# One Perceiver layer on one core: ctx's last k tile in two contiguous halves, the LoRA weights loaded earlier, Wo's row sums at other places

## The chip, the core and the metric

The kernel runs on one core of a Trainium2 chip. The time is device time of one execution in microseconds, and a kernel's figure is the median of several. A profile is the record of one such execution; its span is what the core's own instructions cover.

## The reference

Two batches of 64 tokens, 1024 wide, go through three residual stages. All is f32 at the interface.

```python
# x (2, 64, 1024), ctx (2, 1024, 1024); layernorm without weights
x = x + fake_quant(layernorm(x), s1, z1) @ fake_quant(ctx, s2, z2)       # per batch
x = x + attention(layernorm(x), Wq, Wk, Wv, Wo)                          # causal, 32 query and 8 key heads, rotary
n = layernorm(x)
x = x + n @ (qweight * scales[:, None]).T + bias + 2 * (n @ lora_A.T) @ lora_B.T
```

fake_quant rounds to 0..255 by a scale and a zero point. qweight is int8 (1024 x 1024), lora_A is 16 x 1024, lora_B 1024 x 16.

## The kernel before, in words

The 128 rows (2 batches x 64 tokens) lie on the 128 partitions. Five engines run lists of instructions written out by hand, which meet by semaphores: a `wait_ge` holds back everything behind it on its engine. Nearly all loads are issued by SyncE (SP), on one queue, in one order: x, seven k tiles of ctx (1 MB each, both batches), the last k tile in three pieces by columns (`LAST_PIECES`: 512, 256, 256), the tables (`cst`), Wk, Wq's pieces 0 and 1, Wv, Wq's pieces 2 and 3. Then SP waits until all of ctx is quantised, because Wo goes into the memory of ctx's words (`raw`), and issues Wo's pieces 0 and 1, lora_A (`aTs`), lora_B eight times (`bTs`, 16 partitions each, 64 KB), Wo's pieces 2 and 3, qweight, bias and scales (lines 283 to 314).

**First stage.** VectorE (line 555) rounds ctx tile by tile to bytes in `ctxq`; ScalarE (`quantise_second`, line 355) takes the second batch of the last two k tiles. PE (`cross`, line 755) multiplies each k tile with the quantised x and with two parts of the zero point's rest: per k tile and column piece 6 matmuls, each behind a weight load, into one PSUM bank for each of the three pieces (`XP`). PE takes tile 6 and the pieces of tile 7 in turns. For each piece VectorE adds the residual (line 581) and sums the row into `psum`; after the second piece it adds the first two sums (line 586), and `centre` takes the mean from the rest (line 490). A few matmuls on ones (`keep_warm`, line 730) stand between.

**Second stage.** The centred rows are transposed (line 783); keys, the first half of the queries and the values follow on PE (line 789), then for each half `a` of the heads: scores (line 816), VectorE's `shift` (maximum, line 627, and difference, line 629), ScalarE's exponents (line 382), their transposes (line 827) and copies (line 387), the inverse of the sums (lines 635 to 641, 848, 391), the product with the values (line 840) and `normalise` (line 648). The second half of the queries (line 789) is put between the steps of the first half of the heads, and Wo's matmuls (`output`, line 863) between those of the second.

**Wo's row sums.** The mean for the third layernorm is had from an extra column in front of Wo, which holds each row's sum (`wo_sum`); only the output piece 0 multiplies it, and PE waits for the sums before it (lines 856 and 857). VectorE sums row blocks 0 and 1 (line 620) after the first rotation and before the first scores. ScalarE sums the others (`sum_wo`, line 397), each into its accumulator with a scratch output: block 2 ahead of the first exponents, 3 to 5 after the first inverse, 6 and 7 after the second half of the queries is copied. Blocks 2c and 2c + 1 come with Wo's piece c.

**Third stage.** PE transposes the new rows (line 873) and multiplies them with qweight, widened by GpSimd and ScalarE (lines 463, 426), and lora_A (line 957); lora_B is split by GpSimd into two parts (lines 449 to 453) ahead of lora_A's (lines 457 to 459) and of the widening.

The order on ScalarE around the sums, lines 408 to 418:

```python
sum_wo(2)
exponent(0, 0)
exponent(0, 1)
take_pT(0, 0)
take_pT(0, 1)
take_inverse(0)
for k in (3, 4, 5):
    sum_wo(k)
take_queries(1)
for k in (6, 7):
    sum_wo(k)
exponent(1, 0)
```

## Time and profile before

| | |
|---|---|
| runs | 90.36, 90.39 and 92.22 us; median 90.39 |
| the profiled execution | 90.75 us, its span 89.0 us |
| PE (matmul) busy | 72.7 us, 82% of the span |
| VectorE, ScalarE, GpSimd busy | 53.4, 33.2, 23.4 us |
| loads | 22.83 MB by DMA, on average 257 GB/s over the span |
| granted TensorE clock | full in all 40 slices |

The page and the trace give start and duration of each instruction in us from the span's start. PE is the matmuls, PEld the weight loads that run beside them, DVE is VectorE, ACT ScalarE, POOL GpSimd, SPq the issuing of DMAs on SyncE. "[1.44 <-ACT ...]" behind an instruction is the idle time of its engine before it, and what ended it. L397 is line 397.

### The profile page before, as it was taken

Reading aid. Unit: us, or ns where it says so; the run is one execution under the profiler, and the core shown is the slowest. Engines: PE = TensorE matmul, PEld = TensorE weight load, DVE = VectorE, ACT = ScalarE, POOL = GpSimd, SP = SyncE. Lnnn points to the kernel's source line nnn. Section 1 sums busy time; section 2 is a strip of 40 time slices with the busy share of each in tenths; the row PEclk is TensorE's granted clock in tenths of the full one; section 3 lists DMA queues with packets and bytes.
Section 4 is the critical chain, followed back from the end, with each engine's and each line's share of the span. In section 5 each row is a group of like instructions: output and inputs, shape, how many; then the busy total and the mean of one; then the engine's idle time right before and its main releaser. Section 6 shows DMA issues by size and latency. Waiting matters only on the chain.

```text
span 89.0 us, 1471 instructions
## 1 busy us (share of the span) xinstructions
PE 72.7 (82%) x583; PEld 46.2 (52%) x583; DVE 53.4 (60%) x116; ACT 33.2 (37%) x59; POOL 23.4 (26%) x17
## 2 busy tenths in 40 slices
PE   0039279696579999999999499999989999999950
PEld 0013047463246785446865065457557747786850
DVE  4398999966359555006398381552983146758670
ACT  2400540000392980001073756929477901470000
POOL 7990069600000000000000079939940000000000
PEclk9999999999999999999999999999999999999999
DMA  2899999999999999999999999970000000000113
GB/s 24 331 392 432 427 438 416 427 427 389 321 429 427 438 409 416 416 403 414 413 255 182 313 407 364 377 297 33 0 0 7 0 0 0 0 0 0 51 71 113
DMA packets 6519, 22.83 MB, mean 257 GB/s; under 512 B 753, under 2 KB 2929, under 8 KB 4849
## 3 DMA queue, kind: packets, MB, share of 16 engines
q1 hardware_dynamic: 6224, 22.68, 67.6%
q10 hardware_dynamic: 288, 0.07, 0.4%
q8 instruction: 4, 0.07, 0.3%
q14 instruction: 3, 0.02, 0.1%
HBM read 22.22 MB, written 0.52 MB: 256 GB/s over the span
## 4 chain that ended last, share of the span: by engine, by line
DMA 47%; PE 35%; SPq 6%; DVE 4%; ACT 3%; issue 1%
DMA raw<-wo_dram 25%; DMA raw<-ctx_dram 23%; PE bank L863 13%; PE bank L957 9%; PE bank L789 4%; SPq L287 4%; PE bank L827 2%; DVE ctxq L629 2%; DVE rmax L627 1%; SPq L289 1%; PE bank L840 1%; ACT ctxq L382 1%; ACT q L397 1%; PE bank L848 1%; PE bank L816 1%
## 5 line engine op out<-in xcount | busy, mean ns | idle before, releaser
L863 PE MATMUL bank<-raw,turned 128*128 128x512 f32 (+2 forms) x48 | 15.3, 455 | 0.0
L555 DVE TENSOR_SCALAR ctxq<-raw,sc,par 128x1024 uint8<-128x1024 f32 (+2 forms) x16 | 12.6, 831 | 4.0 <-DMA raw<-ctx_dram 4.0
L789 PE MATMUL bank<-wq,nT 128*128 128x512 f32 x32 | 14.9, 599 | 0.0
L755 PE MATMUL bank<-ctxq,shift_parts 128*64 128x256 f16 (+1 forms) x96 | 10.5, 311 | 3.6 <-ACT ctxq L355 1.7
L863 PEld LDWEIGHTS bank<-raw,turned 128*128 128x128 f32 x48 | 8.6, 190 | 4.6 <-issue 4.0
L730 PE MATMUL bank<-warmb 128*128 128x512 bf16 x18 | 6.0, 476 | 5.9 <-DVE stats L521 5.9
L449 POOL CAST bF<-bTs 128x1024 fp32r<-128x1024 f32 x1 | 1.0, 1037 | 34.7 <-DMA bTs<-bT_dram 34.7
L755 PEld LDWEIGHTS bank<-ctxq,shift_parts 128*64 128x64 f16 x96 | 5.0, 109 | 7.2 <-DVE ctxq L555 4.7
L789 PEld LDWEIGHTS bank<-wq,nT 128*128 128x128 f32 x32 | 5.7, 190 | 5.1 <-issue 5.0
L755 PE MATMUL bank<-ctxq,q1T 128*64 128x256 f16 (+1 forms) x48 | 7.6, 308 | 0.0
L355 ACT ACTIVATE ctxq<-raw,par,sc 128x256 uint8<-128x256 f32 (+2 forms) x4 | 3.1, 816 | 11.1 <-DMA raw<-ctx_dram 11.1
L447 POOL TENSOR_SCALAR x0r<-xs,rowsum 128x1024 f32<-128x1024 f32 x1 | 5.1, 5126 | 5.4 <-DVE rowsum L568 5.4
L730 PEld LDWEIGHTS bank<-warmb 128*128 128x128 bf16 x18 | 1.8, 116 | 8.5 <-issue 8.2
L463 POOL CAST qwa<-raw 128x2048 fp32r<-128x2048 int8 x3 | 5.6, 1900 | 0.0
L603 DVE TENSOR_TENSOR ctxq<-bank,rot_tab 128x512 f32<-128x512 f32 x2 | 1.4, 690 | 6.6 <-PE bank L789 6.6
L279 POOL MEMSET ctxq<- 128x2048 f32 x3 | 5.3, 1805 | 0.0
L957 PE MATMUL bank<-qwa,n_hi 128*128 128x288 f32 (+2 forms) x24 | 5.2, 333 | 0.0
L453 POOL TENSOR_TENSOR bF<-bTs,bF 32x1024 fp32r<-32x1024 f32 x2 | 5.0, 2502 | 0.2
L957 PE MATMUL bank<-qwa,n_lo 128*128 128x288 f32 (+2 forms) x24 | 4.6, 326 | 0.0
L627 DVE TENSOR_REDUCE rmax<-bank 128x8 f32<-128x512 f32 x4 | 2.7, 684 | 2.8 <-PE bank L816 2.8
L957 PEld LDWEIGHTS bank<-qwa,n_hi 128*128 128x128 f32 x24 | 3.7, 191 | 0.5 <-issue 0.3
L397 ACT ACTIVATE q<-raw 128x1024 bf16<-128x1024 f32 x3 | 3.1, 1050 | 2.1 <-DMA raw<-wo_dram 2.1
(117 smaller groups left out, 114.3 us busy)
## 6 DMA issues: line engine op xcount, KB each, us to landing
raw<-ctx_dram SPq DMA_DIRECT2D x7, 1024.0 KB, 12.2
wq<-wq_dram SPq DMA_DIRECT2D x4, 1024.0 KB, 16.9
raw<-wo_dram SPq DMA_DIRECT2D x4, 1024.0 KB, 18.8
wk<-wk_dram SPq DMA_DIRECT2D x1, 1024.0 KB, 14.4
wv<-wv_dram SPq DMA_DIRECT2D x1, 1024.0 KB, 16.4
raw<-qwT_dram SPq DMA_DIRECT2D x1, 1024.0 KB, 19.7
xs<-x_dram SPq DMA_DIRECT2D x1, 512.0 KB, 3.7
raw<-ctx_dram SPq DMA_DIRECT2D x1, 512.0 KB, 20.2
```

The lines of the kernel that those rows point to most:

```text
L279: engine.memset(words, HALF_FILL).then_inc(s_fill[c], 1)
L397: nc.scalar.activation(unused[k % 2], wo[:, k, :], ACT.Copy, accum_out=wo_sum[:, k:k + 1]).then_inc(s_ws, 1)
L447: nc.gpsimd.tensor_scalar(x0r[:, :], xs[:, :], rowsum[:, 1:2], 0.0, ALU.add, ALU.add).then_inc(s_x0r, 1)
L453: nc.gpsimd.tensor_tensor(bF[rows, :], bTs[rows, :], bF[rows, :], ALU.subtract).then_inc(s_bF, 1)
L463: nc.gpsimd.tensor_copy(*wide(piece)).then_inc(s_qwf, 1)
L555: nc.vector.tensor_scalar(to[:, cols], src[:, cols], sc[:, 1:2], par[:, Z2:Z2 + 1], ALU.mult, ALU.add).then_inc(s_u8, 1)
L627: nc.vector.tensor_reduce(top, s4, AX.X, ALU.max).then_inc(s_max, 1)
L730: nc.tensor.matmul(spare[:, 0:HALF], warmb[:, 0:P], warmb[:, :], start=True, stop=True)
L755: last = nc.tensor.matmul(XP[j][toks, 0:c1 - c0], lhsT(toks), ctxq[:, at0 + c0:at0 + c1], start=(k == 0 and n == 0), stop=(k == KT - 1 and ...
L789: last = nc.tensor.matmul(dst, nT[:, k, :], weight(k), start=(k == 0), stop=(k == KT - 1))
L863: last = nc.tensor.matmul(WOP[j][:, 0:n], cT[:, k, :], wo_row[:, k, row0:row0 + n], start=(k == 0), stop=(k == KT - 1))
L957: last = nc.tensor.matmul(FFP[j][:, 0:width], src[:, k, :], qwa[:, k, first:first + width], start=(n == 0 and k == 0), stop=(n == 1 and k ...
```

## The change

ctx's last k tile comes as a DRAM tensor of its own, `ctx_last`, in which each half of the columns (512, both batches) is contiguous in each partition, and lies so in `raw` too (`ctx_words` finds a piece there). `LAST_PIECES` has two entries, so `cross`, the residual, the quantising and the semaphores work on two pieces and two banks, and the small add of two sums goes. lora_A and lora_B are issued right after Wq's piece 0, lora_B (repeated eight times in DRAM beforehand) in one load. VectorE sums Wo's row blocks 1, 6 and 7: 1 after the first inverse sums, 6 and 7 after the last rotation; ScalarE sums 0 before the first exponents, 2 to 4 after the first inverse, 5 after the second queries. PE's waits for the sums follow.

```diff
--- before.py
+++ after.py
@@ -46,7 +46,7 @@
 
 PIECES = [(0, 2), (2, 2), (4, 4)]
 
-LAST_PIECES = [slice(0, HALF), slice(HALF, HALF + 2 * P), slice(HALF + 2 * P, E)]
+LAST_PIECES = [slice(0, HALF), slice(HALF, E)]
 OUT_PIECES = [(0, HALF // 2), (HALF // 2, HALF), (HALF + HALF // 2, HALF // 2)]
 A_COLS = 2 * LORA_R
 WO_PIECES = [(0, 2 * P), (2 * P, 4 * P), (6 * P, 2 * P)]
@@ -65,7 +65,7 @@
 S1, S2, Z1, Z2 = range(4)
 
 
-def build(nc, x, ctx_in, params, consts, wk_in, wv_in, wq_in, wo_in, qwT, aT, bT, bias, scales, out):
+def build(nc, x, ctx_in, ctx_last, params, consts, wk_in, wv_in, wq_in, wo_in, qwT, aT, bT, bias, scales, out):
     with ExitStack() as es:
         def sb(name, shape, dt):
             return es.enter_context(nc.sbuf_tensor(name, shape, dt))
@@ -163,7 +163,7 @@
 
 
         XT = [None, [bank[0], bank[6], bank[1]], [bank[2], bank[3], bank[4]]]
-        XP = [bank[2], bank[3], bank[4]]
+        XP = [bank[2], bank[3]]
         QP, KP, VP = bank[7], bank[5], bank[6]
         KTP, QTP = bank[0], [bank[1], bank[7]]
         SCO = [bank[2], bank[3], bank[4], bank[5]]
@@ -261,6 +261,12 @@
             return [(h, slice(h * HALF, (h + 1) * HALF)) for h in range(2)]
 
 
+        def ctx_words(b, k, cols):
+
+            width = cols.stop - cols.start
+            at0 = unit(b, k) * E + cols.start if k < KT - 1 else unit(0, k) * E + B * cols.start + b * width
+            return raw[:, at0:at0 + width]
+
         def ffn_out(j):
 
             at0 = A_COLS if j == 0 else 0
@@ -283,10 +289,12 @@
         def _(sp):
             sp.dma_start(xs[:, :], x).then_inc(s_x, 16)
             raw_v = raw[:, :].rearrange("p (k b n) -> p k b n", k=KT, b=B)
+            last_words = raw[:, B * (KT - 1) * E:]
             for k in range(KT - 1):
                 sp.dma_start(raw_v[:, k], ctx_in[k]).then_inc(s_ctx[k], 16)
             for j, cols in enumerate(LAST_PIECES):
-                sp.dma_start(raw_v[:, KT - 1, :, cols], ctx_in[KT - 1][:, :, cols]).then_inc(s_ctx[KT - 1 + j], 16)
+                c0, c1 = B * cols.start, B * cols.stop
+                sp.dma_start(last_words[:, c0:c1], ctx_last[:, c0:c1]).then_inc(s_ctx[KT - 1 + j], 16)
             sp.dma_start(cst[:, P:C_ALL], consts[:, P:C_ALL]).then_inc(s_tabs, 16)
             sp.dma_start(wk[:, :, :], wk_in).then_inc(s_wk, 16)
 
@@ -294,6 +302,9 @@
                 h, kk = divmod(c, 2)
                 ks = slice(4 * kk, 4 * kk + 4)
                 sp.dma_start(wq[:, h, ks, :], wq_in[c]).then_inc(s_wq[c], 16)
+                if c == 0:
+                    sp.dma_start(aTs[:, :, :], aT.rearrange("p (k n) -> p k n", k=KT)).then_inc(s_aT, 16)
+                    sp.dma_start(bTs[:, :], bT).then_inc(s_bT, 16)
                 if c == 1:
                     sp.dma_start(wv[:, :, :], wv_in).then_inc(s_wv, 16)
 
@@ -301,10 +312,6 @@
             sp.wait_ge(s_u8a, 1 + len(LAST_PIECES))
             for c in range(4):
                 sp.dma_start(wo[:, 2 * c:2 * c + 2, :], wo_in[c]).then_inc(s_wo[c], 16)
-                if c == 1:
-                    sp.dma_start(aTs[:, :, :], aT.rearrange("p (k n) -> p k n", k=KT)).then_inc(s_aT, 16)
-                    for j in range(P // LORA_R):
-                        sp.dma_start(bTs[j * LORA_R:(j + 1) * LORA_R, :], bT).then_inc(s_bT, 16)
             sp.dma_start(qw_words, qwT.rearrange("(k p) n -> p k n", p=P)).then_inc(s_qw, 16)
             sp.dma_start(bia, bias.partition_broadcast(P)).then_inc(s_bia, 16)
             sp.dma_start(scl, scales.partition_broadcast(P)).then_inc(s_scl, 16)
@@ -352,7 +359,7 @@
             def quantise_second(k, cols):
 
                 u = unit(1, k)
-                nc.scalar.activation(ctx_bytes[:, u * E:(u + 1) * E, 0][:, cols], raw[:, u * E:(u + 1) * E][:, cols],
+                nc.scalar.activation(ctx_bytes[:, u * E:(u + 1) * E, 0][:, cols], ctx_words(1, k, cols),
                                      ACT.Identity, scale=sc[:, 1:2], bias=par[:, Z2:Z2 + 1]).then_inc(s_u8a, 1)
 
             act.wait_ge(s_ctx[KT - 2], 16)
@@ -392,8 +399,8 @@
 
             def sum_wo(k):
                 act.wait_ge(s_wo[k // 2], 16)
-                if k >= 4:
-                    act.wait_ge(s_ws, k - 3)
+                if k >= 3:
+                    act.wait_ge(s_ws, k - 2)
                 nc.scalar.activation(unused[k % 2], wo[:, k, :], ACT.Copy,
                                      accum_out=wo_sum[:, k:k + 1]).then_inc(s_ws, 1)
 
@@ -405,17 +412,16 @@
                 for x in range(2):
                     nc.scalar.activation(v2[x * T:(x + 1) * T, b, :], VP[toks, 0:2 * P], ACT.Copy,
                                          scale=rs[toks, 1, 4:5]).then_inc(s_v2, 1)
-            sum_wo(2)
+            sum_wo(0)
             exponent(0, 0)
             exponent(0, 1)
             take_pT(0, 0)
             take_pT(0, 1)
             take_inverse(0)
-            for k in (3, 4, 5):
+            for k in (2, 3, 4):
                 sum_wo(k)
             take_queries(1)
-            for k in (6, 7):
-                sum_wo(k)
+            sum_wo(5)
             exponent(1, 0)
             exponent(1, 1)
             take_pT(1, 0)
@@ -445,7 +451,7 @@
                 fill(nc.gpsimd, c)
             pool.wait_ge(s_row, 1)
             nc.gpsimd.tensor_scalar(x0r[:, :], xs[:, :], rowsum[:, 1:2], 0.0, ALU.add, ALU.add).then_inc(s_x0r, 1)
-            pool.wait_ge(s_bT, 16 * (P // LORA_R))
+            pool.wait_ge(s_bT, 16)
             nc.gpsimd.tensor_copy(bF[:, :], bTs[:, :]).then_inc(s_bh, 1)
             pool.wait_ge(s_bh, 1)
             for q in (1, 3):
@@ -484,8 +490,7 @@
 
             def centre(i, src, pieces):
 
-                total = psum[:, 0, 0:1]
-                dve.wait_ge(s_psum, 1)
+                total = psum[:, i, 0:1]
                 dve.wait_ge(s_x1, pieces)
                 nc.vector.tensor_scalar(mean[:, i:i + 1], total, psum[:, i, pieces - 1:pieces], -1.0 / E,
                                         ALU.add, ALU.mult).then_inc(s_mean, 1)
@@ -548,11 +553,11 @@
             dve.wait_ge(s_cst, 16)
             nc.vector.tensor_copy(identb[:, :], ident).then_inc(s_cb, 1)
 
-            def quantise(u, cols):
-
-                src = raw[:, u * E:(u + 1) * E]
+            def quantise(b, k, cols):
+
+                u = unit(b, k)
                 to = ctx_bytes[:, u * E:(u + 1) * E, 0]
-                nc.vector.tensor_scalar(to[:, cols], src[:, cols], sc[:, 1:2], par[:, Z2:Z2 + 1],
+                nc.vector.tensor_scalar(to[:, cols], ctx_words(b, k, cols), sc[:, 1:2], par[:, Z2:Z2 + 1],
                                         ALU.mult, ALU.add).then_inc(s_u8, 1)
 
             rest = sc[:, 5:6].to_broadcast([P, T])
@@ -570,10 +575,10 @@
                 if k % 2 == 0:
                     dve.wait_ge(s_fill[k // 2], 1)
                 for b in range(B if k < KT - 2 else 1):
-                    quantise(unit(b, k), slice(0, E))
+                    quantise(b, k, slice(0, E))
             for j, cols in enumerate(LAST_PIECES):
                 dve.wait_ge(s_ctx[KT - 1 + j], 16)
-                quantise(unit(0, KT - 1), cols)
+                quantise(0, KT - 1, cols)
 
             dve.wait_ge(s_x0r, 1)
             for j, cols in enumerate(LAST_PIECES):
@@ -581,10 +586,7 @@
                 nc.vector.scalar_tensor_tensor(out=x1[:, cols], in0=XP[j][:, 0:cols.stop - cols.start], scalar=sc[:, 2:3],
                                                in1=x0r[:, cols], op0=ALU.mult, op1=ALU.add,
                                                accum_out=psum[:, 1, j:j + 1]).then_inc(s_x1, 1)
-                if j == 1:
-                    dve.wait_ge(s_x1, 2)
-                    nc.vector.tensor_tensor(psum[:, 0, 0:1], psum[:, 1, 0:1], psum[:, 1, 1:2], ALU.add).then_inc(s_psum, 1)
-            centre(1, x1, 3)
+            centre(1, x1, 2)
             dve.wait_ge(s_nt, 3)
             nc.vector.tensor_copy(nT[:, 4:8, :], XT[1][2][:, :].rearrange("p (k t) -> p k t", k=4)).then_inc(s_nTb, 1)
 
@@ -615,8 +617,9 @@
             dve.wait_ge(s_q, 1)
             rotate(1, QP[:, :], qr[:, 0:HALF], rot[:, 0:HALF], 16)
 
-            dve.wait_ge(s_wo[0], 16)
-            for k in range(2):
+            def row_sum(k):
+
+                dve.wait_ge(s_wo[k // 2], 16)
                 nc.vector.tensor_reduce(wo_sum[:, k:k + 1], wo[:, k, :], AX.X, ALU.add).then_inc(s_wsv, 1)
 
             def shift(a, j):
@@ -652,9 +655,12 @@
             shift(0, 0)
             shift(0, 1)
             inverse_sums(0)
+            row_sum(1)
             normalise(0)
             dve.wait_ge(s_q, 2)
             rotate(2, QP[:, :], qr[:, HALF:E], rot[:, HALF:E], 16)
+            row_sum(6)
+            row_sum(7)
             shift(1, 0)
             shift(1, 1)
             inverse_sums(1)
@@ -853,8 +859,8 @@
                 at0, n = WO_PIECES[j]
                 row0 = WO_PAD + at0
                 if j == 0:
-                    pe.wait_ge(s_wsv, 2)
-                    pe.wait_ge(s_ws, 4 * a + 2)
+                    pe.wait_ge(s_wsv, 1 + 2 * a)
+                    pe.wait_ge(s_ws, 3 + 2 * a)
                     row0, n = row0 - 1, n + 1
                 for i in range(k0, k1):
                     k = 4 * a + (0, 2, 1, 3)[i]
@@ -877,7 +883,7 @@
 
             pe.wait_ge(s_mb, 1)
             for h in range(2):
-                pe.wait_ge(s_x1, 1 + 2 * h)
+                pe.wait_ge(s_x1, 1 + h)
                 open_scores(h)
             transpose_centred()
 
@@ -1024,9 +1030,11 @@
     def by_tile(w):
         return w.reshape(KT, P, -1).transpose(1, 0, 2)
 
+    by_k = rows("ctx_4096").reshape(B, KT, P, E).transpose(1, 2, 0, 3)
     arrays = {
         "x": rows("x").reshape(P, E),
-        "ctx": rows("ctx_4096").reshape(B, KT, P, E).transpose(1, 2, 0, 3),
+        "ctx": by_k[0:KT - 1],
+        "ctx_last": _np.concatenate([by_k[KT - 1][:, :, cols].reshape(P, -1) for cols in LAST_PIECES], 1),
         "params": params,
         "consts": consts,
         "wk": by_tile(rows("L0_attn_Wk").T),
@@ -1036,7 +1044,7 @@
 
         "qwT": _np.ascontiguousarray(rows("L0_ffn_qweight").T).view(_np.int32),
         "aT": rows("L0_ffn_lora_A").T.reshape(KT, P, LORA_R).transpose(1, 0, 2).reshape(P, KT * LORA_R),
-        "bT": rows("L0_ffn_lora_B").T,
+        "bT": _np.tile(rows("L0_ffn_lora_B").T, (P // LORA_R, 1)),
         "bias": rows("L0_ffn_bias").reshape(E),
         "scales": rows("L0_ffn_scales").reshape(E),
     }
```

## Rows read from the trace of the kernel before

**Rows 1.** The page's chain that ended last, shares of the span by line.

```profile
DMA raw<-wo_dram 25%; DMA raw<-ctx_dram 23%; PE bank L863 13%; PE bank L957 9%; PE bank L789 4%; SPq L287 4%; PE bank L827 2%; DVE ctxq L629 2%; DVE rmax L627 1%; SPq L289 1%; PE bank L840 1%; ACT ctxq L382 1%; ACT q L397 1%; PE bank L848 1%; PE bank L816 1%
```

**Rows 2.** The chain in order of time: start, us, what.

```profile
27.69 21.83 DMA raw<-wo_dram
```

**Rows 3.** PE's timeline, 47 to 58 us: start, us, engine, line, operation.

```profile
46.98 2.84 PE L789 MATMUL bank<-wq,nT 128*128 128x512 f32 x6
51.27 0.66 PE L827 MATMUL bank<-cst,ctxq 128*128 128x128 f32 x4 [1.44 <-ACT ctxq L382]
```

**Rows 4.** ScalarE's timeline, 44 to 56 us.

```profile
45.51 1.94 ACT L406 ACTIVATE v<-bank,rs 64x256 f32<-64x256 f32 x4
49.54 1.06 ACT L397 ACTIVATE q<-raw 128x1024 bf16<-128x1024 f32 x1 [2.09 <-DMA raw<-wo_dram]
...
50.60 1.14 ACT L382 ACTIVATE ctxq<-ctxq 128x512 f32<-128x512 f32 x2
```

**Rows 5.** VectorE's timeline, 44 to 62 us.

```profile
44.55 2.35 DVE L620 TENSOR_REDUCE raw<-raw 128x1 f32<-128x1024 f32 x2 [1.56 <-DMA raw<-wo_dram]
...
47.82 0.69 DVE L629 TENSOR_TENSOR ctxq<-bank,rmax 128x512 f32<-128x512 f32 x1
...
52.84 0.43 DVE L641 COPY rinvX<-rinv 128x512 f32<-128x512 f32 x1
55.25 0.75 DVE L648 TENSOR_TENSOR turned<-bank,x0r 128x256 f32<-128x256 f32 x2 [1.98 <-PE bank L840]
...
58.45 0.69 DVE L610 TENSOR_TENSOR ctxq<-ctxq 128x512 f32<-128x512 f32 x1
61.76 0.69 DVE L627 TENSOR_REDUCE rmax<-bank 128x8 f32<-128x512 f32 x1 [2.61 <-PE bank L816]
```

**Rows 6.** The timeline of three engines, 19 to 29 us.

```profile
19.83 1.54 DVE L555 TENSOR_SCALAR ctxq<-raw,sc,par 128x1024 uint8<-128x1024 f32 x2 [0.79 <-DMA raw<-ctx_dram]
...
23.66 0.81 DVE L555 TENSOR_SCALAR ctxq<-raw,sc,par 128x1024 uint8<-128x1024 f32 x1 [2.30 <-DMA raw<-ctx_dram]
23.73 1.24 ACT L355 ACTIVATE ctxq<-raw,par,sc 128x1024 uint8<-128x1024 f32 x1 [10.94 <-DMA raw<-ctx_dram]
25.11 0.62 PE L755 MATMUL bank<-ctxq,shift_parts 128*64 128x512 f16 x4 [1.66 <-ACT ctxq L355]
...
26.40 0.60 ACT L355 ACTIVATE ctxq<-raw,par,sc 128x256 uint8<-128x256 f32 x1 [0.17 <-DMA raw<-ctx_dram]
...
27.68 0.30 PE L755 MATMUL bank<-ctxq,q1T 128*64 128x256 f16 x2
...
28.06 0.47 DVE L581 SCALAR_TENSOR_TENSOR x<-bank,sc,x0r 128x256 f32<-128x256 f32 x1
...
28.65 0.21 DVE L490 TENSOR_SCALAR mean<-psum 128x1 f32<-128x1 f32 x1
```

**Rows 7.** Groups by shape: busy us, mean ns, idle before.

```profile
L355 ACT ACTIVATE ctxq<-raw,par,sc 128x512 uint8<-128x512 f32 x1 | 0.8, 817 | 0.0
L581 DVE SCALAR_TENSOR_TENSOR x<-bank,sc,x0r 128x512 f32<-128x512 f32 x1 | 0.8, 751 | 0.0
```

**Rows 8.** Stretches: busy us (records) of PE, PEld, DVE, ACT, POOL; clock, DMA, GB/s.

```profile
0.00:21.51 21.51, 11.98 (x112) 6.57 (x114) 17.50 (x37) 3.95 (x6) 11.08 (x9) 1.00 0.92 371
...
26.38:44.53 18.15, 18.01 (x94) 12.11 (x90) 8.02 (x26) 5.39 (x11) 0.00 (x0) 1.00 1.01 418
44.53:49.52 4.99, 4.99 (x79) 2.66 (x76) 4.71 (x6) 2.35 (x5) 0.00 (x0) 1.00 1.07 228
```

**Rows 9.** DMA queues in 21.4 to 22.7 us: packets, MB, share; from 20 none.

```profile
q8 instruction: 1, 0.02, 5.3%
```

**Rows 10.** Wq: issues of pieces 0 and 1, their landing, PE's use.

```profile
16.81 3.22 SPq L296 DMA_DIRECT2D wq<-wq_dram x2
...
DMA to landing us min/median/max: 14.5/14.6/14.7
...
33.84 7.03 PE L789 MATMUL bank<-wq,nT 128*128 128x512 f32 x16
```

## The prediction

> **What bounds the kernel now.** I read the chain of waits first, then PE's timeline where the chain leaves the DMA, then the timelines of the engines that PE waited for, and last the DMA. The chain rests on two loads: 25% of the span on Wo's and 23% on ctx's [rows 1]. The Wo step runs from 27.69 to 49.52 [rows 2] and ends in one PE wait: at 46.98 + 2.84 = 49.82 PE has run out of query matmuls and stands 1.44 us, until the first exponents can be transposed at 51.27 [rows 3]. The exponents are late because ScalarE stands before a row sum of Wo: it is free at 45.51 + 1.94 = 47.45, waits 2.09 for Wo's second piece, sums from 49.54, and only then takes exponents at 50.60 [rows 4], although the shifted scores were ready at 47.82 + 0.69 = 48.51 [rows 5]. So it is the place of that sum in ScalarE's order that costs, not the load as such. The ctx step ends in the first matmul stage. VectorE gets tile 5 at 19.83 and tile 6 at 23.66, 3.8 us apart, where the steady stream of 418 GB/s makes it 1.05 MB / 418 = 2.5 us. The last quarter comes at 26.40; PE, which could start tile 6 only at 25.11, then works without a pause to 27.68 + 0.30 = 27.98 [rows 6, 8].
>
> All sums are made against the profiled execution: 90.75 us, of which 89.0 are the span. The median of the runs is 90.39, so 0.36 goes off at the end.
>
> **Row sums of Wo.** Before the first exponents ScalarE now sums block 0, which lies in Wo's first piece; that was there at 44.55, when VectorE began its own sums [rows 5]. New order: 47.45 + 1.06 + about 0.2 for the read of the sum = 48.7, one exponent of 0.57 (half of 1.14) to 49.3, against 49.82 where PE asks [rows 3, 4]. The wait of 1.44 goes whole. Late next could be VectorE. Its sum of block 1, half of 2.35 = 1.18, lies behind the inverse sums, which end at 52.84 + 0.43, where it has stood idle 1.98 before the normalisation: hidden. Blocks 6 and 7 (2.35) go behind the last rotation, which ends at 58.45 + 0.69 = 59.14, ahead of a wait of 2.61 for the scores: hidden, with 0.26 to spare [rows 5]. Both ends of these gaps move with PE, so the cover stays; queued behind a late block 6 is the second scores' maximum, and if the spare were 0.3 short, PE would get 0.3 of it. On ScalarE three sums still follow the first inverse, and of the two behind the queries one goes away. PE asks for the sums only in the output piece that carries the sum column, after the second exponents. Bounds: 1.44 gained, or 1.1 with the spare overrun. I take -1.44.
>
> **Two halves instead of three pieces.** The last residual instruction is 512 wide (0.751) where it was 256 (0.47), and the small add that joined two sums goes [rows 6, 7]. From PE's last matmul at 27.98 the mean came 0.67 later, at 28.65; now 0.75 + 0.12 = 0.87: +0.2. VectorE and ScalarE quantise with one instruction less each, beside the DMA. PE has 6 matmuls and 6 weight loads fewer per k tile and the same columns; up to tile 5 it waits for data anyway, so nothing.
>
> **The packet in queue 8.** Between tile 5 and tile 6 lies one thing that the steady stream lacks: one packet of the instruction queue, 0.02 MB [rows 9]. Tile 6 is 1.3 us later than the spacing gives (22.3), and the pieces behind it keep the lag. That position moves: a tile makes 24 records in place of 36, so with 40 ahead of tile 0 and 4 of warming, tile 6 begins at record 188 and 226 lies in the last crosses. A position two tiles earlier, 154, lies at the end of tile 4 now (160), about when tile 5 is released at 19.83 + 1.54 = 21.4 [rows 6]. How long a fetch waits between being asked for and served isn't shown; the same two ends make it 0 to about 4 us. So the packet may come as early as now or only after all of ctx. I take the middle: asked for in tile 5 and served while the halves pass (22.3 to 24.8), so that tile 6 is free of it and the last half is held, to 24.8 + 1.3 = 26.1. Then ScalarE's half (0.82) ends at 26.9, PE's last six matmuls (a quarter of the 2.87 from 25.11 to 27.98) at 27.6, and the mean comes 0.87 later, at 28.5: 0.15 ahead of 28.65, the +0.2 included [rows 6, 7]. Bounds of this whole term: +0.2 without any help, -1.15 with the packet behind ctx (first rival).
>
> That rows of 1 and 2 KB become 4 KB shortens the last tile; I count it in the 2.5 us for that tile only, since PE or the held half sets the mean.
>
> A rule speaks against this term. The Trainium skill, "Runtime: NRT & Kernel Launch", section "Instruction fetch mechanics", says that code comes in blocks of 256 instructions by a DMA of the engine's own, and that crossing a block costs one queue bump, mostly hidden. By that rule there is no hold to move and the term is +0.2; by the row it is -0.15.
>
> **The LoRA loads.** 64 + 512 KB now stand ahead of Wq's second piece: 0.59 MB / 418 = 1.4 us for it and all behind it. That piece was issued by 16.81 + 3.22 = 20.0 and landed 14.5 later, at 34.5 at the latest; with 1.4 it is 35.9, and PE needs it half way through its 7.03 from 33.84, at 37.3 [rows 8, 10]. Hidden, with 1.4 left (1.2 after the 0.15). Wo's first piece comes at about 46.0, before ScalarE is free at 47.45. On SP eight issues for lora_B become one, and none of them stands before something that waits. While the eight small loads passed, the stream fell to 228 GB/s for 4.99 us: 4.99 x (1 - 228/418) = 2.3 us lost [rows 8]. If that goes, Wo's last pieces, qweight, bias and scales come earlier, which nobody on the path asks for. GpSimd splits lora_B earlier, in a time in which it only waited for it. Term 0; bounds 0 and the loss in the slower rival.
>
> **Sum.** 90.75 - 1.44 - 0.15 = 89.16; less 0.36 gives 88.8.
>
> **Rivals.**
> - **The packet passes behind ctx** (faster). If PE's position at 21.51 is itself what asks, the packet comes in the last crosses. Then ScalarE quantises its part of tile 6 from 22.4 in 1.24, PE starts at 23.75 and ends 2.87 later at 26.6, the halves (23.5 and 24.8) being in time, and the mean comes at 27.5: -1.15 in place of -0.15, and 87.8. For it: what shifts is a position counted in records. Against: the packet surely waits some time for its turn, so it was asked for earlier. Chance 0.24.
> - **The end of ctx gains nothing.** The packet comes as early as now, or tile 6's delay has another cause. Only the +0.2 is left: 90.75 - 1.44 + 0.2 - 0.36 = 89.15. For it: no row shows which DMA engine was held. Against: the 1.3 us lie just where the packet lies. Chance 0.18. The rule above leads here.
> - **Wo's first piece becomes the late one** (slower). ScalarE's first sum still stands before the exponents. If the single lora_B load loses the 2.3 us that the eight lost, and a later packet of the instruction queue holds Wo's first piece by 1.3, it lands at 44.5 + 1.4 + 2.3 + 1.3 = 49.5, where the second piece landed; the exponents follow 1.25 later at 50.75, against 50.60. PE's wait stays, with 0.15 and the 0.2 on top: 90.75. It begins to bite when the piece lands after 48.4. PE would also wait about 1 us for Wq's second piece, inside the later wait. Against: the new load has rows of 4 KB on all partitions, like the loads around it. Chance 0.05.
>
> **How the numbers follow.** The forecast has 0.50 (its own range 88.4 to 89.2), the rivals 0.24, 0.18 and 0.05, and 0.03 is left for something else. Predicted 88.8. The range takes in the two cases beside it, each with 0.3 to 0.45 for its sizes (the overrun of VectorE's spare on one side): 87.5 to 89.6. Two per cent, about what can be told from no change, is 88.58 below and 92.2 above. Faster by more: the first rival and about a quarter of the forecast, 0.36. Slower by more: 0.02, the rest. Within: 0.62.
>
> **What would show it.** In the changed profile PE's first transposes of exponents (L827 now) have no wait before them, and ScalarE's first row sum has ended when the first scores are shifted, or 0.2 later. If that wait is still there, the main step is wrong. VectorE's first maximum of the second scores starts within 0.1 us of the scores' end. The mean of the first sums stands near 28.5; at 27.5 the first rival holds, at 28.9 the second. The first packet of queue 8 lies after 22.3. PE does not wait for Wq. A time above 89.6 would mean that the exponents weren't what PE waited for; below 87.5, that more than the packet was gained at ctx's end.

## The result, and the profile after

The changed kernel takes 88.06 us (median of four runs, 87.89 to 88.19) against 90.38 for the kernel before: a ratio of 0.974, 95% interval 0.972 to 0.977. The forecast was 88.8. The profiled execution took 87.89 (span 86.1), 2.86 less than the one before. A few executions of a kernel take about 2 us more than its others (92.22 beside 90.04 to 90.39 for the kernel before), and the ratios leave these out.

The page's chain of waits, shares of the span by line, has no load of Wo any more [rows 1 had 25% for it]; PE's key, query and value matmuls (all on L795) stand in its place:

```profile
PE bank L795 25%; DMA raw<-ctx_dram 21%; PE bank L869 13%; PE bank L963 9%; PE bank L761 3%; SPq L294 3%; PE bank L822 2%; PE bank L833 2%; DVE ctxq L632 2%; DVE rmax L630 2%; ACT ctxq L362 1%; PE bank L846 1%; PE bank L789 1%; PE bank L811 1%; PE bank L854 1%
```

The timeline of PE, ScalarE, VectorE and GpSimd behind the first scores (start, us, engine, line, operation; it answers rows 3, 4 and 5):

```profile
45.76 2.84 PE L795 MATMUL bank<-wq,nT 128*128 128x512 f32 x6
48.44 0.60 PE L833 MATMUL bank<-cst,ctxq 128*128 128x128 f32 x4
...
46.25 1.06 ACT L404 ACTIVATE q<-raw 128x1024 bf16<-128x1024 f32 x1
47.32 0.63 ACT L389 ACTIVATE ctxq<-ctxq 128x512 f32<-128x512 f32 x1
...
50.31 0.43 DVE L644 COPY rinvX<-rinv 128x512 f32<-128x512 f32 x1
50.65 1.21 DVE L623 TENSOR_REDUCE raw<-raw 128x1 f32<-128x1024 f32 x1
52.37 0.76 DVE L651 TENSOR_TENSOR turned<-bank,x0r 128x256 f32<-128x256 f32 x2 [0.50 <-PE bank L846]
55.57 0.69 DVE L612 TENSOR_TENSOR ctxq<-ctxq 128x512 f32<-128x512 f32 x1
56.18 2.34 DVE L623 TENSOR_REDUCE raw<-raw 128x1 f32<-128x1024 f32 x2
58.88 0.69 DVE L630 TENSOR_REDUCE rmax<-bank 128x8 f32<-128x512 f32 x1 [0.36 <-PE bank L822]
...
34.03 4.82 POOL L459 TENSOR_TENSOR bF<-bTs,bF 32x1024 fp32r<-32x1024 f32 x2
57.17 5.58 POOL L469 CAST qwa<-raw 128x2048 fp32r<-128x2048 int8 x3
```

ScalarE's row sum starts without a wait, the exponent follows at 47.32, and PE's first transposes (L833) have no wait in brackets. VectorE's moved sums keep 0.50 and 0.36 us of idle time behind them. GpSimd splits lora_B at 34.03, nearly 19 us earlier than before (52.84).

The end of ctx, same columns (it answers rows 6), and VectorE's second mean in the kernel before and in the changed one:

```profile
22.20 0.82 DVE L560 TENSOR_SCALAR ctxq<-raw,sc,par 128x1024 uint8<-128x1024 f32 x1 [0.94 <-DMA raw<-ctx_dram]
23.48 0.55 DVE L560 TENSOR_SCALAR ctxq<-raw,sc,par 128x512 uint8<-128x512 f32 x1 [0.47 <-DMA raw<-ctx_last_dram]
24.79 0.55 DVE L560 TENSOR_SCALAR ctxq<-raw,sc,par 128x512 uint8<-128x512 f32 x1 [0.76 <-DMA raw<-ctx_last_dram]
27.43 0.21 DVE L495 TENSOR_SCALAR mean<-psum 128x1 f32<-128x1 f32 x1
...
23.65 0.62 PE L761 MATMUL bank<-ctxq,shift_parts 128*64 128x512 f16 x4 [0.32 <-ACT ctxq L362]
26.18 0.41 PE L761 MATMUL bank<-ctxq,q1T 128*64 128x512 f16 x2
```

```profile
70.77 0.22 DVE L664 TENSOR_SCALAR mean<-bank,mean 128x1 f32<-128x1 f32 x1 [1.94 <-PE bank L863]
67.90 0.22 DVE L670 TENSOR_SCALAR mean<-bank,mean 128x1 f32<-128x1 f32 x1 [1.94 <-PE bank L869]
```

Tile 6 is there at 22.20 instead of 23.66, PE starts it at 23.65 instead of 25.11, and the mean stands at 27.43 instead of 28.65. The DMA queues of 27 to 29 us, and the stretch up to the packet (busy us and records of PE, PEld, DVE, ACT, POOL; clock, DMA share, GB/s; they answer rows 9 and 8):

```profile
q8 instruction: 1, 0.02, 3.4%
```

```profile
0.00:28.11 28.11, 18.35 (x124) 7.48 (x125) 21.59 (x47) 7.55 (x11) 11.09 (x9) 1.00 0.95 382
```

The first packet of the instruction queue (queue 8, "q8" below) comes at 28.11, behind all of ctx, not at 21.51. Its share, 3.4% of 16 engines over 2 us, is about 1.1 us of one DMA engine (0.034 x 16 x 2, worked out from the row).

**Where the 2.86 us came from.** Two marks cut each trace in three: the start of the first mean and that of the second (70.77 before, 67.90 after). Up to the first: 28.65 to 27.43, -1.22. Between: 42.12 to 40.47, -1.65. Behind the second: 18.2 in both. By the medians the change gives 2.32; the other 0.5 lies in which executions were profiled (90.75 is 0.36 above the median it was costed from, 87.89 is 0.17 below its own).

### The profile page after: what moved, and what is told of

Its sections match the earlier page's. It is cut to its first block, busy times and chain, and to the rows that moved or that the text cites. A ratio compares the mean times of both kernels' runs of the same rounds, so it can differ in the third digit from the quotient of the medians.

```text
span 86.1 us, 1357 instructions
## 1 busy us (share of the span) xinstructions
PE 72.9 (85%) x534; PEld 43.7 (51%) x535; DVE 54.1 (63%) x113; ACT 32.1 (37%) x56; POOL 23.1 (27%) x17
## 4 chain that ended last, share of the span: by engine, by line
PE 63%; DMA 21%; DVE 6%; SPq 4%; ACT 2%; issue 1%; ACTq 0%
PE bank L795 25%; DMA raw<-ctx_dram 21%; PE bank L869 13%; PE bank L963 9%; PE bank L761 3%; SPq L294 3%; PE bank L822 2%; PE bank L833 2%; DVE ctxq L632 2%; DVE rmax L630 2%; ACT ctxq L362 1%; PE bank L846 1%; PE bank L789 1%; PE bank L811 1%; PE bank L854 1%
## 5 line engine op out<-in xcount | busy, mean ns | idle before, releaser
L795 PE MATMUL bank<-wq,nT 128*128 128x512 f32 x32 | 14.9, 599 | 0.0
L560 DVE TENSOR_SCALAR ctxq<-raw,sc,par 128x1024 uint8<-128x1024 f32 (+1 forms) x15 | 12.3, 870 | 2.7 <-DMA raw<-ctx_dram 1.4
L761 PE MATMUL bank<-ctxq,shift_parts 128*64 128x512 f16 x64 | 9.8, 384 | 2.0 <-DVE ctxq L560 1.2
L795 PEld LDWEIGHTS bank<-wq,nT 128*128 128x128 f32 x32 | 5.7, 190 | 5.1 <-issue 4.7
L761 PEld LDWEIGHTS bank<-ctxq,shift_parts 128*64 128x64 f16 x64 | 3.1, 109 | 7.0 <-DVE ctxq L560 4.2
L362 ACT ACTIVATE ctxq<-raw,par,sc 128x512 uint8<-128x512 f32 (+1 forms) x3 | 2.9, 960 | 9.8 <-DMA raw<-ctx_dram 9.3
L761 PE MATMUL bank<-ctxq,q1T 128*64 128x512 f16 x32 | 6.2, 379 | 0.0
## 6 DMA issues: line engine op xcount, KB each, us to landing
raw<-qwT_dram SPq DMA_DIRECT2D x1, 1024.0 KB, 21.5
```

The lines of the kernel that those rows point to most:

```text
L362: nc.scalar.activation(ctx_bytes[:, u * E:(u + 1) * E, 0][:, cols], ctx_words(1, k, cols), ACT.Identity, scale=sc[:, 1:2], bias=par[:, Z2: ...
L560: nc.vector.tensor_scalar(to[:, cols], ctx_words(b, k, cols), sc[:, 1:2], par[:, Z2:Z2 + 1], ALU.mult, ALU.add).then_inc(s_u8, 1)
L761: last = nc.tensor.matmul(XP[j][toks, 0:c1 - c0], lhsT(toks), ctxq[:, at0 + c0:at0 + c1], start=(k == 0 and n == 0), stop=(k == KT - 1 and ...
L795: last = nc.tensor.matmul(dst, nT[:, k, :], weight(k), start=(k == 0), stop=(k == KT - 1))
```

## The experiments

All stretches in one table. The two marks are read from VectorE's timeline. "Copy" and "rotation" are the lines with L644 and L612 above, and the wait is what PE then shows in brackets. The kernel before, measured again beside each group of kernels, had 90.47 (padding, strided halves, sums alone, halves alone), 90.44 (tile 6 shared, LoRA back, both with the split later) and 90.66 (no split); each ratio is to the figure of its group. Waits that do not differ are left out (0.23 or 0.24 in the second half of the heads in all, 0.30 just after the first mean in those with two halves).

| kernel | time, us | first q8 packet | first mean | to the second mean | copy or rotation stretched | PE's wait |
|---|---|---|---|---|---|---|
| before | 90.38 | 21.51 | 28.65 | 42.12 | none | 1.44 (exponents) |
| after | 88.06 | 28.11 | 27.43 | 40.47 | none | none |
| padding | 89.31 | 21.75 | 28.83 | 40.45 | none | none |
| strided halves | 88.31 | 28 to 29 | 27.98 | 40.46 | none | none |
| tile 6 shared | 88.02 | 29 to 30 | 27.58 | 40.48 | none | none |
| sums alone | 89.57 | 21.5 to 22 | (30.33) | 41.83 | copy 0.43 to 1.97 | 1.15 |
| halves alone | 91.08 | 29 to 30 | 27.59 | 43.43 | copy to 2.53 | 1.17 (exponents), 1.35 |
| LoRA back | 88.65 | 30 to 31 | 27.55 | 41.26 | rotation 0.69 to 1.50 | 0.83 |
| LoRA back, split later | 89.02 | 28 to 29 | 27.47 | 41.47 | rotation to 1.69 | 1.02 |
| sums alone, split later | 90.22 | 21.5 to 22 | 28.72 | 41.46 | rotation to 1.69 | 1.02 |
| before, no split | 90.48 | 21.5 to 22 | 28.85 | 41.20 | none | 0.52 (exponents) |
| sums alone, no split | 89.78 | 21.5 to 22 | 28.65 | 41.14 | copy to 1.27 | 0.44 |
| halves alone, no split | 89.55 | 29 to 30 | 27.52 | 42.10 | none | 1.42 (exponents) |
| LoRA back, no split | 88.47 | 27 to 28 | 27.60 | 40.85 | second copy to 0.81 | 0.33 |

The four kernels without a wait in the last column have 40.45 to 40.48 from mean to mean. In each of the others the waits account for what lies above that: the rest is 0.2 for each wait before the exponents' transposes or behind the first copy, and under 0.1 behind the rotation or the second copy. Where lora_B is loaded early, its split meets the rotation of the keys instead, and PE does not wait for that one: 0.48 in the changed kernel, and with the padding 1.50 where the kernel before shows 0.42:

```profile
35.14 1.50 DVE L612 TENSOR_TENSOR kr<-kr,ctxq 128x256 f32<-128x256 f32 x1
```

**The row sums alone.** The kernel before with the third part of the change only.

```diff
-sum_wo(2)
+sum_wo(0)
...
-for k in (3, 4, 5):
+for k in (2, 3, 4):
...
-for k in (6, 7):
-    sum_wo(k)
+sum_wo(5)
```

VectorE's `row_sum(1)`, `row_sum(6)`, `row_sum(7)` and PE's waits go with it as in the change.

> The kernel before, with Wo's row sums at their new places and nothing else. Theory (the exponents waited for the place of the sum alone): PE's 1.44 us wait before the first transposes of exponents goes, the mean of the first sums stays near 28.65 us, and the time is 1.4 to 1.7 us below before, about 88.8. Rival (the sums need the earlier loads too, because Wo's first piece or VectorE's sums of blocks 6 and 7 come late without them): a wait of 0.3 us or more is left before the exponents or before the second scores' maximum, and the time is less than 1.1 us below before.

Measured: 89.57, ratio 0.991 (0.987 to 0.994), 0.90 less than before. The wait before the exponents' transposes is gone, as the theory had it, but a new one stands 4 us later, at a place that neither theory nor rival had; the time is the rival's. The only trace is of an execution of 92.22 us (first mean at 30.33), where the others took 89.51 to 89.59, so only the stretch behind the mean is read. Timeline of three engines:

```profile
52.58 4.85 POOL L452 TENSOR_TENSOR bF<-bTs,bF 32x1024 fp32r<-32x1024 f32 x2
53.22 1.97 DVE L641 COPY rinvX<-rinv 128x512 f32<-128x512 f32 x1
55.25 0.66 PE L851 MATMUL bank<-cst,rinvX 128*128 128x128 f32 x4 [1.15 <-DVE rinvX L641]
```

VectorE's copy of the inverse sums took 1.97 us where it took 0.43 [rows 5]. It started inside GpSimd's first subtraction and ended at 55.19, 0.27 after that one's end (54.92 in the trace). So in this execution a third engine, on nobody's path, sets the time.

**The halves alone.** The change without its other two parts (LoRA loads and sums as before).

```diff
-LAST_PIECES = [slice(0, HALF), slice(HALF, HALF + 2 * P), slice(HALF + 2 * P, E)]
+LAST_PIECES = [slice(0, HALF), slice(HALF, E)]
...
```

> The kernel before, with ctx's last tile in two contiguous halves and nothing else. Theory (the gain at the end of ctx comes from the instruction packet passing behind ctx, and the exponents then wait for Wo's second piece): the packet of queue 8 lies after 24 us, tile 6 is taken by VectorE at about 22.2, the mean stands near 27.4, 1.2 us earlier; the time falls by less than that, 0 to 1.2 us, since ScalarE still stands before Wo's second piece and that piece is bound by the DMA. Rival (the ctx gain passes through whole): 1.2 us or more below before, 89.1.

Measured: 91.08, ratio 1.007 (1.005 to 1.010): slower, although the mean came 1.06 earlier, and so outside of both theory and rival. Timeline, and below it GpSimd's line of the kernel before:

```profile
48.22 1.06 ACT L405 ACTIVATE q<-raw 128x1024 bf16<-128x1024 f32 x1 [1.83 <-DMA raw<-wo_dram]
49.94 0.66 PE L835 MATMUL bank<-cst,ctxq 128*128 128x128 f32 x4 [1.17 <-ACT ctxq L390]
51.43 4.83 POOL L461 TENSOR_TENSOR bF<-bTs,bF 32x1024 fp32r<-32x1024 f32 x2
51.52 2.53 DVE L649 COPY rinvX<-rinv 128x512 f32<-128x512 f32 x1
54.10 0.66 PE L856 MATMUL bank<-cst,rinvX 128*128 128x128 f32 x4 [1.35 <-DVE rinvX L649]
```

```profile
52.84 5.08 POOL L453 TENSOR_TENSOR bF<-bTs,bF 32x1024 fp32r<-32x1024 f32 x2
```

The wait for Wo's second piece stays, but the piece itself comes 1.3 earlier (48.22 for 49.54), and so do the transposes (49.94 for 51.27): it is not in that wait that the gain is lost, as the theory had it. The copy, starting 0.09 after GpSimd's subtraction, is held for all of it, and that takes more than the gain. In the kernel before copy and subtraction had both started at 52.84 [rows 5 have the copy]; the copy ran in 0.43, and GpSimd's two subtractions took 5.08 there instead of 4.80 to 4.85. The copy went first there, and the kernel before had escaped by a hair.

**Padding on PE.** The changed kernel with 30 tiny matmuls on ones put early in PE's list, where PE idles.

```diff
 pe.wait_ge(s_wb, 1)
+for _ in range(30):
+    nc.tensor.matmul(bank[7][0:32, 0:8], warmb[:, 0:32], warmb[:, 0:8], start=True, stop=True)
```

> The changed kernel, with 30 tiny matmuls of 8 columns on PE while it waits for x, so that PE has made as many records at the release of tile 5 as the kernel before. ctx's loads, its layout and all other work are as changed. Theory (the position in PE's instructions sets when the packet of queue 8 comes, and the packet held tile 6 before): the packet lies at 21 to 23 us again, tile 6 or the halves come about 1.3 us later than in the changed kernel, the mean stands at 28.5 to 28.9 and the time is 0.9 to 1.4 us above the changed kernel, about 89.2. Rival (the contiguous rows of 4 KB in place of 1 and 2 KB made the end of ctx faster): tile 6 at 22.2, mean at 27.4, time as the changed kernel, 88.0.

Measured: 89.31, 1.25 above the changed kernel (ratio to before 0.988, 0.985 to 0.991). VectorE's timeline, then the stretch up to the packet:

```profile
22.36 0.82 DVE L560 TENSOR_SCALAR ctxq<-raw,sc,par 128x1024 uint8<-128x1024 f32 x1 [0.95 <-DMA raw<-ctx_dram]
24.87 0.55 DVE L560 TENSOR_SCALAR ctxq<-raw,sc,par 128x512 uint8<-128x512 f32 x1 [1.70 <-DMA raw<-ctx_last_dram]
28.83 0.21 DVE L495 TENSOR_SCALAR mean<-psum 128x1 f32<-128x1 f32 x1
```

```profile
0.00:21.75 21.75, 13.25 (x114) 5.97 (x116) 17.51 (x37) 3.96 (x6) 11.09 (x9) 1.00 0.91 370
```

The packet is back at 21.75, at 114 + 116 = 230 records of PE (226 before [rows 8]), and ctx is late again: here the first half comes at 24.87 in place of 23.48, and tile 6 nearly in time (22.36). The layout of the halves is untouched. So PE's place in its own list brings the packet, and the packet costs the load that it meets. That it does so on a DMA engine that it shares with the load is inferred: the trace names no engine. The table's third column agrees: 21.5 to 22 in all six kernels with the three pieces or the padding, 27 to 31 in all eight without. Which load is held can differ (tile 6 before, the first piece of the last tile here and in "sums alone, no split"). The mean stood between 28.65 and 28.85 in all six but the sums alone (30.33, in the 92.22 us execution), and between 27.43 and 27.98 in the eight.

**Strided halves.** The changed kernel, the last tile left in the old array: each half is then two rows of 2 KB per partition instead of one of 4 KB.

```diff
-sp.dma_start(last_words[:, c0:c1], ctx_last[:, c0:c1]).then_inc(s_ctx[KT - 1 + j], 16)
+sp.dma_start(raw_v[:, KT - 1, :, cols], ctx_last[:, :, cols]).then_inc(s_ctx[KT - 1 + j], 16)
...
```

> The changed kernel, with ctx's last tile in its old layout: two halves still, but each a load of two 2 KB rows per partition, not contiguous. PE's instructions are the same as in the changed kernel. Theory (the packet, not the layout): packet of queue 8 after 24 us, tile 6 at 22.2, last half 0 to 0.4 us later than 24.8, mean 27.4 to 27.8, time 88.0 to 88.4. Rival (the layout made the gain): tile 6 or the last half about 1.2 us later, time about 89.2.

Measured: 88.31, ratio 0.976 (0.973 to 0.980), the mean at 27.98, 0.2 later than the theory had it and far from the rival's 1.2. By the medians the layout is worth 0.25 us, but the intervals overlap; that it is worth anything is not settled.

**The LoRA loads back.** The changed kernel with both loads at their old place, lora_B in eight.

```diff
-if c == 0:
-    sp.dma_start(aTs[:, :, :], aT.rearrange("p (k n) -> p k n", k=KT)).then_inc(s_aT, 16)
-    sp.dma_start(bTs[:, :], bT).then_inc(s_bT, 16)
...
+if c == 1:
+    sp.dma_start(aTs[:, :, :], aT.rearrange("p (k n) -> p k n", k=KT)).then_inc(s_aT, 16)
+    for j in range(P // LORA_R):
+        sp.dma_start(bTs[j * LORA_R:(j + 1) * LORA_R, :], bT).then_inc(s_bT, 16)
...
```

> The changed kernel with both LoRA loads back at their old place, lora_B in eight small ones behind Wo's second piece. Theory (collision): GpSimd's split of lora_B falls again on the stretch in which VectorE copies the first inverse sums; that copy takes about 2 us where the changed kernel shows 0.43, PE then stands about 1 us before the first pieces of the context, and the time is 88.6 to 89.4 us. Rival (the loads' place is worth nothing, as the prediction costed it): copy 0.43 again, no such wait, 88.0 to 88.2.

Measured: 88.65, ratio 0.982 (0.977 to 0.986), 0.59 above the changed kernel. The time is as the theory had it, the place is not. Timeline:

```profile
50.43 0.43 DVE L645 COPY rinvX<-rinv 128x512 f32<-128x512 f32 x1
50.47 1.28 POOL L456 CAST bF<-bTs 128x1024 fp32r<-128x1024 f32 x1 [33.48 <-DMA bTs<-bT_dram]
54.28 2.36 POOL L460 TENSOR_TENSOR bF<-bTs,bF 32x1024 fp32r<-32x1024 f32 x1
55.69 1.50 DVE L613 TENSOR_TENSOR ctxq<-ctxq 128x512 f32<-128x512 f32 x1
57.24 0.65 PE L812 MATMUL bank<-cst,ctxq 128*128 128x128 f32 x4 [0.83 <-DVE ctxq L613]
```

The copy came 0.04 ahead of GpSimd's cast and went through (it is the cast that took 1.28 instead of 1.04). What was held is the rotation's last sum, 1.50 instead of 0.69, and PE stood 0.83 for it.

**The split later.** The kernel with the LoRA loads back, with one more wait on GpSimd ahead of the cast, and the row sums alone with that wait.

```diff
+pool.wait_ge(s_rX, 1)
 pool.wait_ge(s_bT, 16 * (P // LORA_R))
```

> The same as the run with the LoRA loads back, but GpSimd waits for the first inverse copy before it splits lora_B. Theory (collision): the loads are where they were, only the meeting is gone; the first copy takes 0.43 again and the time goes back to 88.0 to 88.4 us, unless the split then meets the second copy. Rival (it is the loads: Wo's pieces later, or the stream slower): the time stays with the run that has the loads back, within 0.2.

> The kernel before with the row sums moved alone, and GpSimd waiting for the first inverse copy before it splits lora_B. Theory (collision ate the gain of the moved sums): the first copy takes 0.43, no wait of PE behind it, and the moved sums give their 1.4 to 1.6 us: 88.8 to 89.0. Rival (the moved sums give only the 0.85 that they gave alone): 89.5, as without that wait.

Measured: 89.02 (ratio 0.986, 0.982 to 0.991) and 90.22 (0.998, 0.996 to 1.001). Theories and rivals all missed. The wait keeps the first copy clear, but in both traces the split now meets the rotation, 1.69 instead of 0.69 (with the loads back it had met it before, at 1.50), and PE's wait behind it is 1.02 in both. The second of them:

```profile
56.86 1.69 DVE L610 TENSOR_TENSOR ctxq<-ctxq 128x512 f32<-128x512 f32 x1
58.61 0.66 PE L809 MATMUL bank<-cst,ctxq 128*128 128x128 f32 x4 [1.02 <-DVE ctxq L610]
```

**No split.** Four kernels without GpSimd's two subtractions: before, the sums alone, the halves alone, and the LoRA loads back. The low part of lora_B is missing from their result; they serve the timing alone.

```diff
-for q in (1, 3):
-    rows = slice(q * P // 4, (q + 1) * P // 4)
-    nc.gpsimd.tensor_tensor(bF[rows, :], bTs[rows, :], bF[rows, :], ALU.subtract).then_inc(s_bF, 1)
-pool.wait_ge(s_bF, 2)
...
-pe.wait_ge(s_bF, 2)
+pe.wait_ge(s_bh, 1)
```

> The kernel before, with GpSimd's two subtractions that form the low part of lora_B left out (the low rows then hold the rounded value again). A control: in the kernel before the first inverse copy took 0.43 and the last rotation sum 0.69, so nothing met the subtractions there. Theory (collision): no change, 90.4 within 0.2. Rival (the subtractions or what follows them on GpSimd cost the kernel before something as well): faster by 0.5 or more.

> The kernel before with the row sums moved alone, and GpSimd's two subtractions of lora_B left out. Theory (the moved sums take 1.54 off the way to the first transposes, and the collision takes it back later): copy 0.43, last rotation sum 0.69, no wait of PE behind either, 88.85 us, which is 0.7 less than the moved sums gave with the subtractions in. Rival (the moved sums are worth only the 0.85 that they gave): 89.5.

> The kernel before with ctx's last tile in halves alone, and the subtractions left out. Theory: the mean comes 1.06 to 1.2 earlier, but ScalarE's row sum still waits for Wo's second piece, which comes no earlier by itself, so that part of the gain is lost in that wait and the rest stays: 90.0 to 90.4, against 91.08 with the subtractions in. Rival (the collision is not what made that kernel slower): 91.1 again.

> The changed kernel with both LoRA loads back at their old place, and the subtractions left out. Theory (the loads' new place is worth only what it keeps apart): last rotation sum 0.69, no wait of PE before the second queries' transposes, 88.05 to 88.2, as the changed kernel. Rival (the loads' place itself is worth the 0.6): 88.65 again.

Measured: 90.48 (ratio 0.999, 0.996 to 1.003), 89.78 (0.993, 0.988 to 0.999), 89.55 (0.989, 0.984 to 0.993) and 88.47 (0.977, 0.971 to 0.982). The control stands: before lost nothing to the subtractions (its 41.20 in the table is of its fastest execution, 90.04, in which Wo's second piece came 0.7 earlier). The halves alone take 1.5 us less without them, better than expected, and their copy takes 0.43: the collision is what had made that kernel slower. The two others missed their theories. The sums alone did not gain (a ratio of 0.993 where it was 0.991), and the LoRA loads back gained 0.18 by the medians, within the intervals, and 0.41 of the stretch. In both, other GpSimd work met a copy. In the sums alone it is the cast of lora_B. In the LoRA loads back it is the widening of qweight, which waited 1.05 for its load, started at 58.45 instead of 57.17 and had not ended when the second copy came:

```profile
51.49 1.04 POOL L448 CAST bF<-bTs 128x1024 fp32r<-128x1024 f32 x1 [34.46 <-DMA bTs<-bT_dram]
51.54 1.27 DVE L637 COPY rinvX<-rinv 128x512 f32<-128x512 f32 x1
52.87 0.66 PE L847 MATMUL bank<-cst,rinvX 128*128 128x128 f32 x4 [0.44 <-DVE rinvX L637]
```

```profile
58.45 5.58 POOL L466 CAST qwa<-raw 128x2048 fp32r<-128x2048 int8 x3 [1.05 <-DMA raw<-qwT_dram]
63.49 0.81 DVE L641 COPY rinvX<-rinv 128x512 f32<-128x512 f32 x1
64.36 0.66 PE L851 MATMUL bank<-cst,rinvX 128*128 128x128 f32 x4 [0.33 <-DVE rinvX L641]
```

**Tile 6 shared.** An attempt to go below the changed kernel: VectorE takes the second column half of tile 6's second batch from ScalarE, and PE takes the halves in that order.

```diff
-quantise_second(KT - 2, slice(0, E))
+quantise_second(KT - 2, slice(0, HALF))
...
+if k == KT - 2:
+    quantise(1, k, slice(HALF, E))
...
```

> The changed kernel, with the second batch of ctx's tile 6 quantised in two column halves, ScalarE the first and VectorE the second, and PE taking the halves in that order. Theory (PE's start at tile 6 is set by ScalarE's 1.24 us, and from there PE runs without a pause): PE starts 0.5 us earlier, at about 23.1, the mean of the first sums comes 0.25 to 0.3 earlier, at about 27.15, and the time is 87.8. Rival (the last half's arrival sets the end): PE waits before the last half, the mean stays at 27.4, and the time at 88.06.

Measured: 88.02, ratio 0.975 (0.971 to 0.979): no different. PE's timeline, and ScalarE's line of the last half:

```profile
23.39 0.62 PE L763 MATMUL bank<-ctxq,shift_parts 128*64 128x512 f16 x4
25.91 0.62 PE L763 MATMUL bank<-ctxq,shift_parts 128*64 128x512 f16 x4 [0.39 <-ACT ctxq L362]
24.95 0.82 ACT L362 ACTIVATE ctxq<-raw,par,sc 128x512 uint8<-128x512 f32 x1 [0.52 <-DMA raw<-ctx_last_dram]
```

PE starts earlier (23.39, where 23.1 was expected) and then stands 0.39 for the last half: the rival held. With the packet out of the way and PE early, the arrival of the last half is what bounds this stage.

## Why the prediction was right, and where not

The time, 88.06, lies below the forecast's own range (88.4 to 89.2). The whole range holds it because it reached down to the first rival, which had 87.8 and a chance of 0.24; a drop of over 2% had been given 0.36. So the row sums were foreseen, and the packet's part came as the rival had it.

The profiled execution became 2.86 shorter, and the sum had 1.59 (1.44 + 0.15). Of the 1.27 between, 1.07 belong to the packet and 0.2 to the exponents. The median lies only 0.74 below the forecast, because 0.36 was taken off for the profiled execution of before, and that of after lies 0.17 below its own median (1.27 - 0.36 - 0.17 = 0.74). That the errors offset each other in part is luck: both come from which executions were profiled.

- **Row sums of Wo: right, mis-sized.** "The wait of 1.44 goes whole" held, but the term is worth 1.6: from the mean to the first transposes 22.62 before (51.27 - 28.65) and 21.01 after (48.44 - 27.43). The bracket counts from the modelled end of the matmuls before (49.82); without a wait the next group starts ahead of that end (48.44 against 45.76 + 2.84 = 48.60). That is the worth in the execution that was profiled: Wo's second piece does not always come at the same time, and the control without the split, in an execution of 90.04, shows a wait of 0.52 there. The term also needs the rest of the change: the sums alone gave 0.90, the halves alone cost 0.61, and with the early loads the three gave 2.32. A sum of separate terms, as the prediction made it, does not show that.
- **VectorE's cover: right.** 0.36 to spare behind blocks 6 and 7, where 0.26 was worked out; block 1 hidden.
- **The halves' last residual: right.** From PE's last matmuls (26.18 + 0.41 = 26.59) to the mean 0.84; 0.87 was put.
- **The packet: this step failed.** "I take the middle: asked for in tile 5 and served while the halves pass" put the mean at 28.5. The first rival held: packet behind ctx, PE from 23.65 (23.75 was put), mean at 27.43 (27.5). The mechanism is shown by the padding. The error was to put the request two tiles ahead of record 226: with 6 matmuls and 6 weight loads less a tile the packet moved behind ctx altogether. The changed kernel had made 226 records by 25.6 and the packet came at 28.11, with 124 + 125 = 249. Its place is no fixed count of records, then (226 to 230 in the six kernels that have it early, 243 to 272 in the eight others); what sets its moment exactly stays open. The rule of the Trainium skill that was weighed there, "Runtime: NRT & Kernel Launch", "Instruction fetch mechanics", that a block's crossing is mostly hidden, leaves out what these runs show: where the fetch met a load with work waiting for it, the kernel lost 1.25, though no wait of PE there is put down to its code.
- **The LoRA loads: "Term 0" fits the kernel before and is wrong for the changed one.** The loads alone were not moved in any run; that before loses nothing to the split is shown by the control (90.48). PE never waited for Wq, nor ScalarE for Wo's first piece; the third rival did not arise. But the early split of lora_B keeps VectorE's first copy and the rotation of the second queries clear of GpSimd: with the loads back, the kernel loses 0.59. The prediction had looked at GpSimd's wait for the load and not at what GpSimd's work does to VectorE's. It also had qweight come earlier, "which nobody on the path asks for": with the loads back and no split, the widening of a later qweight held the second copy, and PE stood 0.33 for it. The Trainium skill, "SBUF — State Buffer", "Who interferes with whom", has such a rule: a VectorE copy that runs in a mode with two ports, which its operands can allow, and GpSimd shut each other out, and so do a VectorE instruction with two SBUF inputs and a GpSimd instruction that reads SBUF; whoever comes first holds the shared ports for its whole instruction. The trace agrees in both directions: copies of 1.97 and 2.53 and sums of 1.50 and 1.69 where GpSimd was first, a cast of 1.28 where the copy was.

What stays open: in the sums alone the median (89.57) is lower than the profiled stretch of 41.83 gives with a mean at 28.65 (28.65 + 41.83 + 18.2 = 88.7, and 1.8 from span to time, 90.5), so the meeting was likely shorter in its other executions; no trace of one was taken. That the kernels with the loads back are longer by the meetings is shown by the stretches and the waits: 41.26, 41.47 and 40.85 are 0.79, 1.00 and 0.38 above the changed kernel's 40.47, and PE's waits there are 0.83, 1.02 and 0.33. A kernel with the loads back and no meeting at all was not found.

## What to carry to other kernels

A gain on one engine shifts the others' work against each other: after each change look for instructions whose duration grew, above all VectorE's copies and two-input sums beside GpSimd work, and move the GpSimd work to a stretch where VectorE is idle or reads PSUM, or where nobody waits for what it holds up. Count instructions as well as columns on an engine that streams its code during a load that the path waits for. Take a wait's price from start to start of a fixed pair of marks, not from the bracket.

## What was not expected of the hardware

- VectorE's 128x512 copy (0.43 us) and its 128x512 sum of two SBUF operands (0.69) ended about 0.3 and 0.55 us after the GpSimd instruction that they met, however long they had stood. VectorE's row sums (1.21) and its sums with an operand in PSUM (0.69, 0.41) kept their durations beside the same GpSimd work.
- A packet of 0.02 MB in the instruction queue goes with a delay of one load of ctx by 1.2 to 1.3 us, counted from tile 5 so that an earlier lag stays out (tile 6: 23.66 - 19.83 = 3.83 before, 22.20 - 19.71 = 2.49 after; the first half: 24.87 - 19.87 = 5.00 with the padding, 23.48 - 19.71 = 3.77 after).
